# A second score product with the keys in rows takes the place of the transposes of the probabilities, in the attention of a decoder layer

## The edit

The maxima are still taken from scores with queries in rows, but those scores are then dropped. Per pair of heads, TensorE transposes the maxima into a row (`flip_m`), ScalarE and VectorE add a shift and split the row into two halves, and four transfers place them as extra rows of the score operands in `stack` (which now holds three products of halves, 96 rows, and 32 rows for this). A second score product (`turned_piece`) then has keys in rows, and takes the maximum off by those extra rows. ScalarE makes the exponentials from PSUM with a bias for each key, GpSimd sets to zero what lies above the diagonal, and the halves are split from SBUF, one instruction of ScalarE and one of VectorE for a head. The values get two columns more (34 for 32), one of them ones, so that their product gives the softmax sums. A unit now takes one step more, the six early projections are spread over steps 16 to 18, and the fetch of the next stage starts in step 18 where it started in step 17. GpSimd builds constant rows at the very start.

```diff
+TURNED = ((0,), (1, 3), (2,))
+KEYS_AT = {0: 0, 1: BANK, 3: BANK + 3 * P, 2: 2 * BANK}
+HEAD_COLS = 2 * BANK + 2 * P
...
+VW = HD + 2
...
-        for s in range(UNITS - 2, UNITS + 2):
+        for s in range(UNITS - 2, UNITS + 3):
...
+    t_score = [banks[4], banks[5], None]
+    score[2], t_score[2] = score[0], t_score[0]
+    m_row = banks[4][0:2 * TB, 2 * P:3 * P]
...
+        def place_m(u, unit_par, pair):
+            wait(sp, m_done, u * 2 + pair + 1)
+            for half in (HI, LO):
+                for n in range(2):
+                    row = ROWS + half
+                    target = stack[row:row + 1, unit_par, 2 * pair + n, 0, :]
+                    source = m_half[half][TB * n:TB * n + TB, pair, :]
+                    sp.dma_start(target.bitcast(fp32), source.bitcast(fp32)).then_inc(m_placed[pair], 16)
...
-                wait(sp, scored, (s - 1) * HG * 3)
                 for j in range(HG):
-                    for r in range(4):
-                        a, b = r // 2, 2 + r % 2
+                    wait(sp, t_scored, ((s - 2) * HG + j + 1) * 3)
+                    for r, (a, b) in enumerate(((0, 2), (0, 3), (1, 2))):
                         rows, to = slice(HD * j, HD * j + HD), slice(HD * r, HD * r + HD)
                         sp.dma_start(stack[to, par, j, :, :].bitcast(fp32),
                                      qk[rows, a:b + 1:b - a, :].bitcast(fp32)).then_inc(stacked[j], 16)
...
+            if isinstance(s, int) and s == UNITS + 2:
+                sp.wait_ge(biased, 3 * HEADS)
                 sp.wait_ge(x_done, 3 * C)
                 sp.wait_ge(w_done, 3 * UNITS + EARLY)
                 dense_fetch.start(sp)
...
+        def mask(h, slot):
+            pool.wait_ge(exp_done, h * 3 + 3)
+            pool.sem_inc(masking, 1)
+            blocks = prob_t[:, slot, :].rearrange("p (a c) -> p a c", c=2 * P)[:, 0:5:2, 0:P]
+            nc.gpsimd.affine_select(blocks, blocks, [[0, 3], [1, P]], ALU.is_ge, 0.0, base=0, channel_multiplier=-1)
+            alone = prob_t[:, slot, KEYS_AT[3]:KEYS_AT[3] + P]
+            nc.gpsimd.affine_select(alone, alone, [[1, P]], ALU.is_ge, 0.0, base=0,
+                                    channel_multiplier=-1).then_inc(masked, 1)
...
-                if has(s, -1 if j else -2):
-                    h = (s - 1) * HG + j - 1
-                    for k, (lo, hi) in enumerate(PIECE_AT):
-                        act.wait_ge(flipped, h * 3 + k + 1)
-                        if k == 0:
-                            wait(act, o_done, h - 1)
-                        nc.scalar.activation(pt_half[HI][:, (j - 1) % 2, lo:hi], flip[k][:, 0:hi - lo],
-                                             ACT.Copy, scale=PROB_UP).then_inc(pt_hi_done, 1)
...
+                if has(s, -2):
+                    act.wait_ge(masked, h + 1)
+                    wait(act, o_done, h - 1)
+                    nc.scalar.activation(pt_half[HI][:, j % 2, :], prob_t[:, j % 2, :], ACT.Copy).then_inc(p_hi_done, 1)
...
-                    for i in (3, 2, 0, 1):
-                        cols = probs[:, j % 2, BLOCK_AT[i]:BLOCK_AT[i] + P * (i + 1)]
-                        last = nc.scalar.activation(cols, cols, ACT.Exp, bias=neg_top[:, j % 2, i:i + 1],
-                                                    scale=scale, accum_out=sums[:, 1 - par, j, i:i + 1])
-                    last.then_inc(exp_done, 1)
...
+                if turned:
+                    exp_piece(t, (j + 1) % 2, 0)
+                    exp_piece(t, (j + 1) % 2, 1)
...
+        def m_hi(u, pair):
+            n = u * 2 + pair
+            act.wait_ge(m_flipped, n + 1)
+            wait(act, m_placed[pair], u * 64)
+            nc.scalar.activation(m_half[HI][:, pair, :], m_row, ACT.Identity,
+                                 bias=m_shift[:, bass.ds(n, 1)]).then_inc(m_hi_done, 1)
+        def exp_piece(h, slot, k):
+            act.wait_ge(t_scored, h * 3 + k + 1)
+            if k == 0:
+                wait(act, p_done, h - 1)
+            first = KEYS_AT[TURNED[k][0]]
+            for i in TURNED[k]:
+                lo, width = KEYS_AT[i], T - P * i
+                last = nc.scalar.activation(prob_t[:, slot, lo:lo + width], t_score[k][:, lo - first:lo - first + width],
+                                            ACT.Exp, bias=exp_bias[:, bass.ds(h + i * HEADS, 1)], scale=scale)
+            last.then_inc(exp_done, 1)
...
+            wait(dve, biased, h * 3 + k)
...
-        def pt_lo(h, j, k):
-            lo, hi = PIECE_AT[k]
-            dve.wait_ge(pt_hi_done, h * 3 + k + 1)
-            nc.vector.scalar_tensor_tensor(out=pt_half[LO][:, (j - 1) % 2, lo:hi], in0=flip[k][:, 0:hi - lo],
-                                           scalar=PROB_UP, in1=pt_half[HI][:, (j - 1) % 2, lo:hi],
-                                           op0=ALU.mult, op1=ALU.subtract).then_inc(pt_done, 1)
+        def p_lo(h, slot):
+            dve.wait_ge(p_hi_done, h + 1)
+            nc.vector.tensor_tensor(pt_half[LO][:, slot, :], prob_t[:, slot, :], pt_half[HI][:, slot, :],
+                                    ALU.subtract).then_inc(p_done, 1)
+        def m_lo(u, pair):
+            dve.wait_ge(m_hi_done, u * 2 + pair + 1)
+            nc.vector.scalar_tensor_tensor(out=m_half[LO][:, pair, :], in0=m_row,
+                                           scalar=m_shift[:, bass.ds(u * 2 + pair, 1)],
+                                           in1=m_half[HI][:, pair, :].bitcast(fp32),
+                                           op0=ALU.add, op1=ALU.subtract).then_inc(m_done, 1)
...
+                scores = has(s, -1)
+                h = (s - 1) * HG + j
+                if scores:
+                    bias_scores(h, j, 0, (s - 1) * 2 + j // 2)
+                    bias_scores(h, j, 1, (s - 1) * 2 + j // 2)
+                if j == 0 and has(s, -2):
+                    m_lo(s - 2, 1)
+                if j == 2 and has(s, -1):
+                    m_lo(s - 1, 0)
...
+                if has(s, -2):
+                    p_lo((s - 2) * HG + j, j % 2)
...
-        def flip_piece(h, slot, k):
-            if k == 0:
-                pe.wait_ge(exp_done, h + 1)
-            wait(pe, pt_done, h * 3 + (1 if k == 2 else 0))
-            lo, hi = PIECE_AT[k]
-            for col in range(lo, hi, P):
-                last = nc.tensor.transpose(flip[k][:, col - lo:col - lo + P], probs[:, slot, col:col + P], ident)
-            last.then_inc(flipped, 1)
+        def turned_piece(h, j, unit_par, k):
+            wait(pe, exp_done, h * 3 + (1 if k == 2 else 0))
+            base = KEYS_AT[TURNED[k][0]]
+            for i in TURNED[k]:
+                first, width = KEYS_AT[i] - base, T - P * i
+                last = nc.tensor.matmul(t_score[k][:, first:first + width], stack[:, unit_par, j, 1, P * i:P * i + P],
+                                        stack[:, unit_par, j, 0, P * i:T], start=True, stop=True)
+            last.then_inc(t_scored, 1)
+        def flip_m(u, pair):
+            pe.wait_ge(biased, (u * HG + 2 * pair + 2) * 3)
+            wait(pe, exp_done, (u * HG + 2 * pair - 1) * 3)
+            nc.tensor.transpose(m_row, top[:, pair, :, :].rearrange("p h b -> p (h b)"), ident).then_inc(m_flipped, 1)
...
+        def values(h, head, unit_par, s):
+            pe.wait_ge(p_done, h + 1)
+            if head == 0:
+                pe.wait_ge(v_done, s - 1)
+            wait(pe, o_sum_done, h)
+            for i in range(TB):
+                for n in range(2 * (i + 1)):
+                    key, half = n // 2, n % 2
+                    col, first, parts = KEYS_AT[key] + P * (i - key), i * VP * VW, VP - half
...
+            opening = isinstance(s, int) and s == 1
             done = 0
+            def project_next(count):
+                nonlocal done
+                if works(s, 0):
+                    project(s, par, batch, range(done, done + count))
+                    done += count
             for j in range(HG):
+                scores, turned = has(s, -1), has(s, -1 if j == 3 else -2)
+                h, t = (s - 1) * HG + j, (s - 1) * HG + j - 3
+                unit_par = 1 - par if j == 3 else par
+                a, b, c, d = (4, 2, 2, 4) if isinstance(s, int) and s == UNITS + 1 else (6, 3, 3, 6)
+                if opening and j == 0:
+                    project_next(a + b + c)
+                    flip_tables()
                 if scores:
+                    pe.wait_ge(stacked[j], s * 48)
                     score_piece(h, j, 1 - par, 0)
                     score_piece(h, j, 1 - par, 1)
+                if isinstance(s, int) and s == UNITS + 2 and j == 0:
+                    project(UNITS + 1, 1, 0, range(2 * 3 * C, 2 * 3 * C + 12))
+                if j == 0 and has(s, -2):
+                    flip_m(s - 2, 1)
+                if j == 2 and has(s, -1):
+                    flip_m(s - 1, 0)
+                if not (opening and j == 0):
+                    project_next(a)
+                if turned:
+                    if j in (1, 3):
```

(220 more changed lines are left out.)

180 lines of the change are left out of this document (96 added, 84 removed).

## The program it belongs to

```python
qkv = einsum('bsd,od->bso', x, w_qkv) + b_qkv            # o = 3072
scores = einsum('bqhd,bkhd->bhqk', q, k) / sqrt(32) + slope[h] * (key - 511)
scores = where(query >= key, scores, -1e9)
attn = softmax(scores, axis=-1)
out = einsum('bhqk,bkhd->bqhd', attn, v).reshape(B, S, D)
x = layernorm(x + out @ w_out.T + b_out)
```

## Baseline

| what | value |
|---|---|
| median of 3 runs | 1522.12 us (1522.11 to 1523.01) |
| the profiled execution: its time, its span | 1522.48 us, 1520.7 us |
| granted TensorE clock over the span | 0.999 |
| busy share of the span: PE, DVE, ACT, POOL | 99%, 44%, 44%, 23% |
| 100 to 420 us: PE busy in each stretch of 40 us | 40.00 us |
| the same, DVE, ACT, POOL | 28 to 30, 29 to 33, 18 to 27 us |
| chain that ended last: PE, share of the span | 95% |
| of it the projections L646, the transposes L667, the values L734, the scores L657 | 17.8%, 4.5%, 3.0%, 2.6% |

### One profiled run, no edit

One profiled execution on the slowest core, in us unless ns is written; L12 is line 12 of the kernel. 1 busy time (PEld: TensorE's weight loads), 2 busy tenths in 40 slices (PEclk: granted clock), 3 DMA queues, 4 the chain that ended last, 5 costly groups with the idle time before them and its releaser, 6 DMA issues.

```text
span 1520.7 us, 24323 instructions
## 1 busy us (share of the span) xinstructions
PE 1508.7 (99%) x8342; PEld 1104.4 (73%) x8342; DVE 669.8 (44%) x1435; ACT 664.4 (44%) x1373; POOL 355.5 (23%) x257
## 2 busy tenths in 40 slices
PE   8999999999999999999999999999999999999998
PEld 6888888888887888888888885544468844444786
DVE  5777777777774648622234464312110042121012
ACT  5787777777875333323234432311123322111332
POOL 6555454554662333444000000000000000000000
PEclk9999999999999999999999999999999999999999
DMA  8564563554753422233233331222212214222122
GB/s 268 144 160 142 131 178 108 148 163 110 190 173 140 166 83 86 94 125 108 65 97 91 87 92 46 84 81 72 80 62 73 87 56 152 69 83 83 54 71 97
DMA packets 68375, 167.12 MB, mean 110 GB/s; under 512 B 10064, under 2 KB 10832, under 8 KB 68304
## 3 DMA queue, kind: packets, MB, share of 16 engines
q1 hardware_dynamic: 67728, 165.13, 36.7%
q10 hardware_dynamic: 576, 1.05, 0.2%
HBM read 124.19 MB, written 8.39 MB: 87 GB/s over the span
## 4 chain that ended last, share of the span: by engine, by line
PE 95%; ACT 1%; POOL 1%; issue 1%; DVE 1%; DMA 0%; SPq 0%; DVEq 0%; POOLq 0%; ACTq 0%
PE bank L1722 25%; PE bank L646 18%; PE bank L1133 14%; PE bank L1766 12%; PE bank L1433 11%; PE bank L667 5%; PE bank L734 3%; PE bank L657 3%; PE bank L1778 1%; PE bank L607 1%; POOL w_lo L296 0%; PE bank L1451 0%; PE bank L699 0%; PE bank L712 0%; PE bank L1155 0%
## 5 line engine op out<-in xcount | busy, mean ns | idle before, releaser
L1722 PE MATMUL bank<-x2t_hi,gu 128*128 128x512 f16 x896 | 339.6, 379 | 0.0
L1722 PE MATMUL bank<-x2t_lo,gu 128*128 128x512 f16 x896 | 339.6, 379 | 0.0
L646 PE MATMUL bank<-t_hi,w_hi 128*128 128x512 f32 x408 | 174.8, 428 | 0.0
L1722 PEld LDWEIGHTS bank<-x2t_hi,gu 128*128 128x128 f16 x896 | 87.7, 98 | 105.5 <-issue 0.5
L1722 PEld LDWEIGHTS bank<-x2t_lo,gu 128*128 128x128 f16 x896 | 87.7, 98 | 105.1
L1766 PE MATMUL bank<-wd,h_hi 128*128 128x512 f32 x416 | 162.2, 390 | 0.0
L1766 PE MATMUL bank<-wd,h_lo 128*128 128x512 f32 x416 | 161.9, 389 | 0.0
L646 PE MATMUL bank<-t_lo,w_hi 128*128 128x512 f32 x408 | 160.9, 394 | 0.0
L296 POOL TENSOR_TENSOR w_lo<-w_raw,w_hi 128x1024 fp32r<-128x1024 f32 x52 | 125.1, 2406 | 152.2 <-ACT w_hi L355 152.2
L646 PE MATMUL bank<-t_hi,w_lo 128*128 128x512 f32 x408 | 160.3, 393 | 0.0
L1632 DVE SCALAR_TENSOR_TENSOR gated<-bank,gated 128x512 f32<-128x512 f32 x56 | 38.7, 692 | 245.3 <-PE bank L1722 245.3
(11 more groups left out here) (157 smaller groups left out, 2577.7 us busy)
## 6 DMA issues: line engine op xcount, KB each, us to landing
stack<-qk SPq DMA_DIRECT2D x256, 128.0 KB, 2.4
gu<-in_gate_up SPq DMA_DIRECT2D x56, 512.0 KB, 3.4
w_raw<-in_wqkv SPq DMA_DIRECT2D x46, 512.0 KB, 4.8
dw_raw<-in_dense SPq DMA_DIRECT2D x42, 512.0 KB, 3.5
ctx_raw<-in_ctx SPq DMA_DIRECT2D x64, 256.0 KB, 2.7
wd_raw<-in_down SPq DMA_DIRECT2D x56, 256.0 KB, 2.6
att_t_scratch<-att_t SPq DMA_DIRECT2D x16, 256.0 KB, 5.0
resid<-in_x SPq DMA_DIRECT2D x2, 2048.0 KB, 10.8
```

The costliest lines, as they stand in the source:

```text
L646: last = nc.tensor.matmul(proj[(par + kind) % 2][:, :], w_half[a][:, kind, c, :], x_half[b][:, batch, c, :], start=(n % (3 * C) == 0), sto ...
L1722: last = nc.tensor.matmul(bank[:, :], gu[:, p, g, c, :], x2t_half[half][:, b, c, :], start=(c == 0 and half == HI), stop=(c == C - 1 and h ...
```

## Timing with the edit

New time over old: 1.0286, so slower.

The changed kernel takes 1566.10 us (median, 1563.82 to 1567.51) against 1522.26 us before: ratio 1.0286, 95% interval 1.0268 to 1.0303. The profiled execution has a span of 1565.8 us (1520.7 us before).

The account below looks back on a forecast made before the run. TensorE was taken to set the time in the attention, up to about 470 us. From 1522.26 us, 13 us less work, about 3 us of new waits and 3 us at the end gave a stated 1514 us, between 1502 and 1531.

Parts of the forecast that it names:

- the new waits: TensorE waiting for VectorE to read the row of maxima, about 3 us; longer pipeline end and later next-stage fetch, 3 us.
- TensorE's own sum: In the attention: 22 us less from transposes against score product, about 5 and 4 us back for maxima and values, 13 us less.
- The wait for the row of maxima: Twice a unit TensorE waits until VectorE, behind its first bias pieces, has read the row: 0 to 0.3 us, 32 times.
- The longer path of exponentials, mask and halves: In the attention, the path to the probabilities' halves has a slot of over 6 us and should hide, costing nothing.
- The ends: At the attention's end, one more pipeline step and only 24 projections (5.5 us) to hide the next stage's fetch: 3 us added.
- The other side: Maxima's path 0.7 us longer than TensorE's cover at 32 places, 22 us, plus end 3 us: 1534 us; slower given 0.20.

## Review

### Why the prediction was wrong

Forecast were 1514 us, between 1502 and 1531 and most likely faster than before; measured were 1566.10 us, 2.9% slower. The step that failed is the account of the new waits: 3 us in all for a row of maxima that TensorE must wait for, 3 us for the end, and nothing for the longer path of the probabilities. The runs showed waits that cost some 44 us more than before: five edits of order, which leave the work as it is, took the time from 1566.10 to 1521.84 us.

**The main cause.** The change makes a small row of maxima something that TensorE waits for, and that row passes through four instruction streams that work in order: ScalarE's, VectorE's, the queue of transfers, and TensorE's own. Whatever stands long in one of them now stops TensorE. The largest piece is in three steps near the end of the attention, from 13 to 16, which took 108.2 us where the kernel before took 83.5 us: 24.6 of the 45.1 us between the profiled executions. There ScalarE's stream had, ahead of the maxima, a split of data that was still being loaded (a wait of 13.61 us, for which TensorE stood 11.93 us); the change had moved these splits forward by up to two slots, and the prediction gave no price to that. And the queue of transfers had a wait for a landing store and four loads of 256 KB ahead of the maxima. With the splits put back alone the kernel took 1556.7 us, about 9 us less. In a kernel in which the waits of the steps before were mended as well (1537.86 us), sending the maxima ahead of those loads took off another 11.9 us, to 1525.98 us, and the three steps were down to 84.5 us.

**TensorE's own sum: of the right size.** Forecast were 13 us less, from transposes taken off and a second score product put in. With the waits for maxima and values mended, a step between 2 and 13, which are alike (like steps), takes 27.06 us against 27.73 us, 0.67 us less, some 11 us over 16 steps, and 0.35 us of such a step is still a wait for exponentials. The sum was no answer to the question of time. (Added up, its terms, 13 us less and 3 and 3 us more, give 1515 us and not 1514.)

**The wait for the row of maxima: under-sized, and seen at one place only.** Forecast were 0 to 0.3 us, 32 times, about 3 us. In the like steps it is 0.45 and 0.52 us, twice a step. TensorE was ready 2.2 us after it began the scores, as forecast (260.66 us), but VectorE began its bias pieces 0.69 us after the scores began (0.5 was assumed), and a new wait of 0.17 us stands between the pieces, so that the low half of the maxima ends at 261.04 us. The step counted VectorE's stream alone and left out ScalarE's and the queue of transfers, whose blocks cost far more.

**"The longer path of exponentials, mask and halves has a slot of over 6 us and should hide": wrong.** The instruction of VectorE that makes the low half of the probabilities now reads both its inputs from SBUF, where one came from PSUM before. In one slot of four it meets GpSimd's work on the weights and takes 3.69 us in place of 1.48 us, and the values wait. The Trainium skill says in "SBUF — State Buffer", section "Who interferes with whom", that a VectorE instruction with two SBUF inputs contends with a GpSimd instruction that reads SBUF, and that the ports they share are an exclusive lock. The trace agrees: the instruction, begun 0.28 us behind GpSimd's, ends 1.35 us after GpSimd's ends, about its own length, and with the GpSimd work moved behind GpSimd's masking it took 1.48 us and the kernel 1557.67 us, 8 us less. Moving the maxima's low half forward in VectorE's stream alone gained nothing measurable (1565.35 us), since the values then waited over 1.2 us for that same instruction; with both moved, and the splits put back, the like steps fell from 28.5 to 27.06 us. Either wait alone hid part of the other.

**The ends: under-sized, and the start left out.** 3 us were added for the longer pipeline and the later fetch of the next stage; step 16 to the end is 4.7 us longer (2.9 us with all the waits named here mended). At the start eight transfers of constant rows stood in the queue ahead of the first maxima, and start to step 2 took 6.5 us more. With them sent a step earlier the kernel gained 4.1 us.

**The other side.** The strongest way to slower was put at 0.7 us more for each of 32 rows of maxima and 1534 us in all. The direction was that of the measured time, but one uniform wait was not what happened: about half of the loss fell on three steps.

With all five places mended the kernel takes 1521.84 us, as long as before (ratio 0.9996). TensorE still waits there for exponentials (7.4 us in 19 waits) and has the longer end; what mending these would bring was not tried.

### What to carry to other kernels

When a change puts a small new result on the path of the bounding engine, follow it through every in-order stream, the queue of transfers too, and look at the steps that differ (first, last, change of batch): a wait there that cost nothing stops everything once something urgent stands behind it. Take two waits of one step away together before one is called harmless. And when an instruction's input moves from PSUM to SBUF, look at what GpSimd reads in that time.

### What the runs showed of the hardware

The exclusion works both ways, and on masks too: in the changed kernel the low halves of weights on GpSimd took 2.39 us where no such VectorE instruction met them, but 3.46 us once in each like step, where VectorE's began 0.27 us ahead, and up to 3.70 us elsewhere (mean 2,931 ns over the kernel, 2,406 ns before). In GpSimd's timeline of after, a mask that read 128x384 took 0.52 us alone and 1.48 us while VectorE held on:

```profile
258.47 0.52 POOL L355 TENSOR_SCALAR_AFFINE_SELECT prob_t<-prob_t 128x384 f32<-128x384 f32 x1
...
264.82 1.48 POOL L355 TENSOR_SCALAR_AFFINE_SELECT prob_t<-prob_t 128x384 f32<-128x384 f32 x1 [0.26 <-ACT prob_t L517]
```

A long stand costs more than itself: after TensorE's stand of 11.93 us the granted clock was at 0.50 from 410 to 416 us, the lower level (1.2 GHz), and 0.70 on average in the 6 us behind that, and the four transposes of values, 0.60 us in other steps, took 1.05 us (TensorE's timeline of after):

```profile
376.45 0.60 PE L858 MATMUL bank<-consts,v_t 128*128 128x128 f32 x4
417.45 1.05 PE L858 MATMUL bank<-consts,v_t 128*128 128x128 f32 x4
```
